# Eight gather slots, latent operands made inside the gelu loop, late tiles placed by TensorE in all three expert layers

## The diff under test

- The ring has eight slots (`RING = 8`) in all three expert layers. The first layer also treats its last two tiles as late.
- `route` zeroes all result rows itself: POOL clears a tile `zeros`, and SP stores it in four DMAs ahead of the tokens. The indirect DMAs with zeros are gone.
- `gelu_experts` makes the latent operands in its loop (`LatentOperands`, class in place of a function): POOL at tiles 10 and 12, DVE at 16 and 20, PE at 19, ACT at 18 and 20, the spreading of keys and the last of the values on DVE between the results of the last tiles. Its combine is in the same block. Its onehots are made at j = 5 and 6. 58 idle matmuls stand at the end of PE's part.
- The combine of the first layer adds the two rows of a token, and scales them once (`add_equal`).
- Statistics come in halves of four tiles, with a power of four columns each; users wait for the half that they need. This holds for every stage that normalises.
- `gated_experts`: two PSUM banks for turned slots; the expert's index is read one tile ahead; the onehots are made at j = 4 and 6; where the inner width is 256, two idle matmuls stand in each of the first 21 tiles, and the banks are cleared and the first late tile placed inside the loop.
- Several SBUF tiles share one (`shared`), and `scores_rhs` is common to three attentions.

```diff
-        for t in range(NT):
-            self.stats_of_tile(dve, t)
-        self.join_stats(dve)
+        for half in range(2):
+            for t in range(4 * half, 4 * half + 4):
+                self.stats_of_tile(dve, t)
+            self.join_half(dve, half)
...
     def gpsimd(self, pool):
         pool.wait_ge(self.keep.half_made, 1)
-        pool.wait_ge(self.var_ready, 1)
-        pool.tensor_tensor(self.rstd[:], self.var_eps[:], self.keep.neg_half[:, 0:NT], ALU.pow)\
-            .then_inc(self.rstd_ready, 1)
+        for half in range(2):
+            of = slice(4 * half, 4 * half + 4)
+            pool.wait_ge(self.var_ready, half + 1)
+            pool.tensor_tensor(self.rstd[:, of], self.var_eps[:, of], self.keep.neg_half[:, of], ALU.pow)\
+                .then_inc(self.rstd_ready, 1)
...
@@ route, SP @@
+                if routes.late:
+                    rows_of = routes.results[FIRST_ROW:SPARE, :].rearrange("(p a t) d -> p a t d", p=P, a=4)
+                    sp.wait_ge(sem["zeros_set"], 1)
+                    for n in range(4):
+                        sp.dma_start(rows_of[:, n], zeros[:]).then_inc(sem["rows_zeroed"], 16)
                 sp.wait_ge(sem["xn_ready"], NT)
...
@@ move_tiles @@
-        if j == AHEAD - 1 and routes.late:
-            pool.memset(zeros[:], 0.0).then_inc(sem["zeroed"], 1)
-            pool.wait_ge(sem["zeroed"], 1)
-            for late in range(TILES - routes.late, TILES):
-                pool.indirect_dma_start(routes.results, bass.IndirectOffsetOnAxis(ap=routes.row_of[:, late:late + 1], axis=0),
-                                        zeros[:], None).then_inc(keep.zeros_scattered, 16)
...
@@ gelu_experts, PE, in the loop and behind it @@
                     kernels.tensor(pe, j)
+                    latent.tensor(pe, j)
...
-                layer3(j, 1)
-                layer3(j + 1, 0)
+                layer3(j, 1, expert_index(pe, routes, j))
+                pe.wait_ge(latent.sem["k_kept"], 1)
+                pe.wait_ge(latent.sem["v_kept"], 2)
+                for bank in combine.late:
+                    pe.matmul(bank.rearrange("p (t k) -> p t k", k=P), keep.iota[:, 0:1].to_broadcast([P, P]),
+                              keep.iota[:, None, :].to_broadcast([P, 4, P]), start=True, stop=False, skip_group_check=True)
+                layer3(j + 1, 0, expert_index(pe, routes, j + 1))
+                for n, late_tile in enumerate(late_tiles):
+                    pe.wait_ge(sem["onehot_made"], n + 1)
+                    pe.wait_ge(sem["result_kept"], late_tile + 1)
+                    for t in range(NT):
+                        mm = pe.matmul(combine.late[t // 4][:, (t % 4) * D:(t % 4 + 1) * D], onehot[:, n, t, :],
+                                       results[:, late_tile % RING, :], start=False, stop=(n == late - 1),
+                                       skip_group_check=True)
...
+                idle_matmuls(pe, keep, ps_x, 58)
...
@@ gelu_experts, DVE, behind the loop @@
                 for n in range(j - 2, TILES):
-                    keep_result(n, n % AHEAD, n // AHEAD)
+                    if n > j - 2:
+                        latent.spread_keys(dve, n - j + 1)
+                    if n == j:
+                        latent.spread_keys(dve, B - 1)
+                    if n == j - 1:
+                        latent.finish_values(dve)
+                    keep_result(n, n % RING, n // RING)
...
@@ gated_experts, PE @@
                 for j in range(TILES):
                     up(j + 1)
-                    if j:
-                        turn_slots(j + 2)
-                    down(j)
-                pe.wait_ge(sem["gated_ready"], late_tiles[0] + 1)
-                clear_late()
-                for n in range(LATE):
+                    if own_late_banks and j < late_tiles[0]:
+                        idle_matmuls(pe, keep, combine.late[0], 2)
+                    turn_slots(j + 2)
+                    down(j, e)
+                    if j + 1 < TILES:
+                        e = expert_index(pe, routes, j + 1)
+                    if own_late_banks and j == late_tiles[0]:
+                        clear_late()
+                    if own_late_banks and j > late_tiles[0]:
+                        place(j - 1 - late_tiles[0])
+                if not own_late_banks:
+                    pe.wait_ge(sem["gated_ready"], late_tiles[0] + 1)
+                    clear_late()
+                for n in range(late - 1 if own_late_banks else 0, late):
                     place(n)
...
@@ Combine, first layer @@
+        def add_equal(dve):
+            for b in range(B):
+                dve.wait_ge(self.loaded[b], 16)
+                dve.tensor_tensor(self.mine[:, 2 * b:2 * b + 2, 0, :], self.mine[:, 2 * b:2 * b + 2, 0, :],
+                                  self.mine[:, 2 * b:2 * b + 2, 1, :], ALU.add).then_inc(self.added, 1)
+            for b in range(B):
+                dve.wait_ge(self.added, b + 1)
+                scaled(dve, b, self.mine[:, 2 * b:2 * b + 2, 0, :], self.added)
+            for b in range(B):
+                dve.wait_ge(self.late_made, 1 + b // 2)
+                dve.wait_ge(self.added, B + b + 1)
+                scaled(dve, b, late_rows(b), self.done)
+                if b:
+                    weighted_stats(dve, b - 1)
+            weighted_stats(dve, B - 1)
...
@@ LatentOperands, its part on PE @@
+    def tensor(self, pe, j):
+        sem, ps = self.sem, self.ps
+        if j == 19:
+            pe.wait_ge(*self.ps_free)
+            pe.wait_ge(self.w.loaded, 112)
+            pe.matmul(ps[:, 0, 0:B * C], self.w.wk[:], self.keep.ctx_t[:], start=True, stop=True).then_inc(sem["k_made"], 1)
+            pe.wait_ge(sem["ctx_doubled"], 1)
+            for b in range(B):
+                mm = pe.matmul(ps[:, 1, b * D:(b + 1) * D], self.ctx_twice[:, b, :, :].rearrange("p e k -> p (e k)"),
+                               self.w.wv[:], start=True, stop=True)
+            mm.then_inc(sem["v_made"], 1)
```

More of the change, by code:

```diff
@@ L821, in _ @@
                 pool.tensor_scalar(centring[:], keep.identity[:], -1.0 / P, None, ALU.add).then_inc(sem["centring_made"], 1)
+                if routes.late:
+                    pool.memset(zeros[:], 0.0).then_inc(sem["zeros_set"], 1)
                 pool.memset(ones[:], 1.0).then_inc(sem["tables_set"], 1)
@@ L1022, in move_tiles @@
     if routes.late:
-        for u in range(AHEAD):
+        for u in range(RING):
             pool.wait_ge(keep.scattered[u], routes.scatters_after[u])
-        pool.wait_ge(keep.zeros_scattered, routes.zeros_after)
         pool.drain()
@@ L1043, in gelu_experts @@
     with Scope(nc, name) as s:
-        slots, slots_t = s.sb("slots", [P, AHEAD, D]), s.sb("slots_t", [P, 2, P])
+        slots, slots_t = s.sb("slots", [P, RING, D]), s.sb("slots_t", [P, 2, P])
         own1, own2 = s.sb("own1", [P, 2, chunks, P]), s.sb("own2", [P, 2, chunks, hidden])
         act1, act2 = s.sb("act1", [P, 2, chunks, P]), s.sb("act2", [P, 2, chunks, P])
-        results = s.sb("results", [P, AHEAD, D])
+        results = s.sb("results", [P, RING, D])
         ps = s.psum("ps", [P, 6, 512])
         kernels = ConvKernels(s, keep, conv_weights, taps)
+        latent = LatentOperands(s, keep, *next_operands, kernels.ps, (kernels.sem["taps_ready"], 2))
+        combine.late, combine.late_made = [kernels.ps[:, n] for n in range(2)], s.sem("late_made")
+        late = routes.late
+        late_tiles = list(range(TILES - late, TILES))
+        row_of, second = s.sb("row_of", [P, late]), s.sb("second", [P, late])
+        second_i, onehot = s.sb("second_i", [P, late], U32), s.sb("onehot", [P, late, NT, P])
+        distance = s.sb("distance", [P, late, NT])
         ps_x, ps_y = ps[:, 0], ps[:, 1]
@@ L1058, in _, with beside @@
             def _(pool):
-                move_tiles(pool, keep, sem, routes, slots, results, 8, kernels.gpsimd)
+                def beside(pool, j):
+                    kernels.gpsimd(pool, j)
+                    latent.gpsimd(pool, j)
+                move_tiles(pool, keep, sem, routes, slots, results, 8, beside)
             block.sync(load_ahead)
@@ L1231, in _ @@
             def _(pool):
-                move_tiles(pool, keep, sem, routes, slots, results, 7, zeros=zeros)
+                move_tiles(pool, keep, sem, routes, slots, results, 7)
             @block.tensor
@@ L1359, in _, with late_distances, mark @@
                 first = late_tiles[0]
+                def late_distances():
+                    steps.add(dve.tensor_copy(row_f[:], routes.row_of[:, first:TILES]))
+                    steps.wait(dve)
+                    steps.add(dve.tensor_tensor(token_f[:], row_f[:], second[:, first:TILES], ALU.add))
+                    steps.wait(dve)
+                    steps.add(dve.tensor_scalar(row_f[:], token_f[:], 0.5 / NT, -1.0 / NT, ALU.mult, ALU.add))
+                    steps.wait(dve)
+                    for n in range(late):
```

(24 more changed lines are left out.)

430 lines of the change are left out of this document (222 added, 208 removed).

## The program it belongs to

```python
x = x + tanh(g_xattn[l]) * attention_l(layernorm(x), ctx)
x = x + tanh(g_ffn[l]) * ffn_l(layernorm(x))
```

## The kernel as it stood

| | us |
|---|---|
| shown runs, median of 3 | 766.62 (763.84 to 767.48) |
| profiled execution | 755.09 |
| its span, first to last instruction | 753.3 |
| PE, DVE, ACT, POOL busy in the span | 644.7, 398.0, 319.4, 241.7 |
| gelu experts, about | 200 to 345 |
| operands and combine, about | 350 to 367 |
| gated experts 2 with combine, about | 433 to 517 |
| gated experts 3 with combine, about | 680 to 753 |

### One profiled run, no edit

One profiled execution on the slowest core, in us unless ns is written; L12 is line 12 of the kernel. 1 busy time (PEld: TensorE's weight loads), 2 busy tenths in 40 slices (PEclk: granted clock), 3 DMA queues, 4 the chain that ended last, 5 costly groups with the idle time before them and its releaser, 6 DMA issues. The chain is left out here.

```text
span 753.3 us, 15557 instructions
## 1 busy us (share of the span) xinstructions
PE 644.7 (86%) x5411; PEld 547.4 (73%) x5411; DVE 398.0 (53%) x1096; ACT 319.4 (42%) x891; POOL 241.7 (32%) x292
## 2 busy tenths in 40 slices
PE   5988788798899999996999899994966999887874
PEld 4657676477799999996768899993644667676753
DVE  5675448764644534434795745454745455165433
ACT  1296221694144534542195256531721344434430
POOL 2044001144344545214430266632000111026772
PEclk9999999999999999998997999997998999999998
DMA  5498000000400001002490111220000000011223
GB/s 183 156 348 315 0 1 1 1 1 2 105 25 22 24 22 28 17 12 67 188 329 5 30 41 49 51 81 3 0 1 1 3 2 2 2 30 40 54 54 102
DMA packets 29807, 45.14 MB, mean 60 GB/s; under 512 B 7666, under 2 KB 16514, under 8 KB 29474
## 3 DMA queue, kind: packets, MB, share of 16 engines
q1 hardware_dynamic: 24738, 33.99, 14.0%
q0 software_dynamic: 4416, 9.10, 4.8%
q10 hardware_dynamic: 576, 1.05, 0.4%
HBM read 37.48 MB, written 6.64 MB: 59 GB/s over the span
## 5 line engine op out<-in xcount | busy, mean ns | idle before, releaser
L1088 PE MATMUL experts_ps<-experts_act,experts_own 128*128 128x128 f32 x736 | 86.7, 276 | 0.0
L1088 PEld LDWEIGHTS experts_ps<-experts_act,experts_own 128*128 128x128 f32 x736 | 84.9, 194 | 0.0
L1135 ACT ACTIVATE experts_act<-experts_ps,experts_b 128x128 f32<-128x128 f32 x184 | 52.6, 368 | 74.2 <-PE experts_ps L1088 53.1
L1253 PE MATMUL gated_ps_in<-gated_slots_t,gated_own 128*128 128x128 f32 x552 | 71.8, 281 | 1.5 <-DVE gated_slots_t L1337 1.4
L1253 PEld LDWEIGHTS gated_ps_in<-gated_slots_t,gated_own 128*128 128x128 f32 x552 | 66.4, 195 | 3.4 <-DVE gated_slots_t L1337 2.6
L1165 DVE COPY experts_own<-experts_w 128x2048 f32 x23 | 28.2, 1225 | 58.8 <-PE experts_ps L1088 58.8
L1007 POOL DMA_INDIRECT gated_slots<-ffn_tokens,keep_ffn_token x46 | 44.7, 972 | 40.9 <-issue 30.8
L617 POOL TENSOR_TENSOR attention_e<-attention_e,core_inverse 128x1024 f32<-128x1024 f32 x16 | 31.5, 1968 | 75.7 <-DVE core_inverse L723 75.7
L1007 POOL DMA_INDIRECT experts_slots<-ffn_tokens,keep_ffn_token x23 | 36.5, 1588 | 57.2 <-PE experts_ps L1069 44.4
L1311 ACT ACTIVATE gated_own<-experts_w_in 128x1024 f32 (+1 forms) x46 | 38.7, 844 | 24.0 <-PEq L804 16.9
L1263 PE MATMUL gated_ps_y<-experts_w_out,gated_gated 128*128 x276 | 40.3, 283 | 7.7 <-issue 3.3
(11 more groups left out here) (428 smaller groups left out, 1424.6 us busy)
## 6 DMA issues: line engine op xcount, KB each, us to landing
experts_w<-in_L_ffn_W SPq DMA_DIRECT2D x1, 8192.0 KB, 38.1
experts_w_in<-in_gated_in SPq DMA_DIRECT2D x1, 4096.0 KB, 12.4
experts_w<-in_L_ffn_W SPq DMA_DIRECT2D x1, 2048.0 KB, 9.7
combine_mine<-ffn_results SPq DMA_DIRECT2D x8, 256.0 KB, 3.8
experts_w_out<-in_gated_out SPq DMA_DIRECT2D x1, 2048.0 KB, 17.0
ffn_tokens<-route_xn SPq DMA_DIRECT2D x3, 512.0 KB, 5.9
experts_w_in<-in_L_ffn_gate_w SPq DMA_DIRECT2D x1, 1024.0 KB, 19.5
experts_w_in<-in_L_ffn_up_w SPq DMA_DIRECT2D x1, 1024.0 KB, 22.0
```

Of the source, the lines that this page charges most:

```text
L1088: mm = pe.matmul(ps_2[u][:, c * P:(c + 1) * P], own2[:, u, k, c * P:(c + 1) * P], act1[:, u, k, :], start=(k == 0), stop=(k == chunks - 1))
L1135: act.activation(to[:, u, c, :], source[u][:, c * P:(c + 1) * P], ACT.Gelu, bias=bias[:, bass.ds(e * chunks + c, 1)]).then_inc(done, 1)
L1253: mm = pe.matmul(ps_in[:, j % 2, c * P:(c + 1) * P], own[:, j % 2, c, :], slots_t[:, j % 2, :], start=True, stop=True)
```

## Measured

Faster: a run takes 0.56% less time than it did.

The changed kernel takes 756.0 us (median of 20 runs, 751.6 to 761.3), the kernel before, run beside it, 760.7 (20 runs, 755.0 to 767.5): a ratio of 0.9944, 95% interval 0.9918 to 0.9970. The forecast of 757.4 holds the time, but by luck: two errors cancel. It was worked out from the three runs shown, whose 766.6 lies 5.9 above the median of the 20. And of the change it claimed -9.25 us; measured are -4.7, and in a second comparison (756.8 against 760.1, ratio 0.9974, 0.9942 to 1.0007) -3.3. Half of the gain is missing, and two profiles laid side by side show where to look.

What follows compares the result with a forecast made beforehand. PE was taken to bound the gelu and second expert layers, POOL's indirect DMAs the third. Terms -2.8 - 0.2 - 1.4 - 0.4 + 0.25 + 1.4 - 0.7 - 5.4 = -9.25 took 766.62 to 757.4 us, likeliest 754.5 to 759.5, range 753 to 762.

Steps and rivals of the forecast that it cites:

- Gelu exit, -5.4: From layer 3 of tile 21 to the first latent normalisation: PE's order sets the end, 361.96 in place of 367.39, -5.4 us.
- The other chain: At the gelu exit, scatter, loads, adds, statistics and power, estimated to end at 356.2, 5.4 us before PE's end.
- Third layer, -2.8: Third expert layer: without memset and two zero scatters, POOL's saturated queue starts 2.81 us sooner, all reaching the end; -2.8.
- DVE's two-input operation did not hold POOL up: Read from a gather beside the onehots taking 0.96 us, against a mean of 0.97; the skill's opposite statement was set aside.
- LoRA norm, -1.4: Statistics by halves: the last four normalisations in the LoRA norm end at 81.8 in place of 83.23, -1.4 us.
- The operands after it, +0.25: Second operands stage, DVE busy 19.7 of 22 us: one more tensor_scalar from the statistics by halves costs +0.25 us.
- Gelu loop, +0.7: PE's new matmuls at j = 19 cost +1.4 us; part of a PE wait at 227.17 comes back, -0.7.
- DVE's new work: Rival: DVE's added work stalls PE in the gelu loop, up to 5 us, giving 762.4; chance 0.12.
- Second layer, -0.2: Second expert layer, PE-bound: the third slot turning leaves the way of the second "up", -0.2 us.
- Its combine, -0.4: Combine of the second layer: with statistics by halves only the second power is left at the end, -0.4 us.
- Routings, 0: Zeroing result rows in the routings costs 0, at worst 1 us in each of three; statistics by halves there also 0.
- more than forecast: Rival: PE enters the latent attention and gated layers without a pause, and block-end gaps go; another -3, 754.4; chance 0.12.

## Looking back

### Why the prediction was right, and where it was not

- *What bounds the kernel:* right in every stage. Taking idle matmuls from the third layer did nothing; taking them from the gelu exit gave the 7.2 us by which they outlasted the power.
- *Gelu exit, -5.4:* -5.44, from 25.93 to 20.49. The idle matmuls took 13.12, reckoned were 13.11. The other chain was put 1.7 us too late: the power ended 13.0 us after layer 3 of tile 21, against 14.7. (The -4.3 for a half-clock start should read -4.5: 14.05 in place of 13.11.)
- *Third layer, -2.8:* -1.95. The two scatters and the memset gave what was reckoned; the failed step is "all of it reaches the end" together with "DVE's two-input operation did not hold POOL up". The change moves the onehots into the loop, beside POOL's saturated queue, and an issue that begins inside one waits for its end: 0.8 us for the one of 1.78. Where the issues fall otherwise, the held ones are others: without the layer's idle matmuls two, of 1.26 and 1.44, with four slots two, of 1.60 and 1.74; always the onehot's end plus 0.84 to 0.87. The earlier trace rows misled: that gather began 0.10 before the end of the first onehot and 0.02 before the start of the second, so it had next to nothing to wait for. The interference that the prediction set aside for this row is what the traces show. At the gelu exit it held the scatter of tile 20 to 1.70, which cost nothing behind the 58 idle matmuls.
- *LoRA norm, -1.4:* -1.67. The operands after it, +0.25: from the first statistic to the attention's first minimum 22.48 us in place of 22.26, and 22.25 with the statistics in one piece: +0.22.
- *Gelu loop, +0.7:* from the first turning to layer 3 of tile 21 it is 137.92 and 137.83 against 136.43 and 137.13. Against the second profile of before, which had a low stretch as long in that loop's first tiles (206 to 213), it is +0.75. DVE's new work did not reach PE.
- *Second layer, -0.2:* +0.14. *Its combine, -0.4:* from the last scatter to the first causal normalisation it is 18.96 and 17.77 before and 17.67 to 18.79 with the change; a gain of 0.4 is not to be seen in that. The sum below takes -0.25. *Routings, 0:* 0, by the run without zero stores.

These sum to -5.44 - 1.95 - 1.67 + 0.22 + 0.75 + 0.14 - 0.25 = -8.2 us, one less than forecast, and that one is mostly the held issue. The larger step that failed is the sum itself, which took every stage behind the change as it was. The latent attention got 2.2 us or more longer, in ten of eleven profiles, by time at the lower clock. The rival "more than forecast" had argued the reverse, that PE comes into it without a pause and gains 3. Before, a stretch at the lower level fell into PE's pause and the matmuls that nobody waited for the earlier trace rows; with the pause gone the exit is at 1.00, and the attention has the lower level for some 16 us in place of 10. That the one stretch became the other is a reading and not shown: with no idle matmuls at the exit PE pauses again, for 6.61 us, and the attention is no shorter (52.49). What is shown is the use of a pause with idle matmuls behind it: without these the kernel before is slower too. With the 2.2 the sum is -6.0; the medians show -4.7 and -3.3. The 1 to 3 us between lie within what the causal attention (143 to 152 in the same code) and the routings shift from one execution or version to the next; whether the change makes low stretches there likelier is open, three profiles of before being too few.

Routing 1 took 16.97 and 18.55 us in two executions of the kernel before, whose ends lie 5.2 us apart, 0.7%: more than the whole change is worth. The Trainium skill ("TensorE: Matmul & The Clock Gate", Part 1: The HAM clock gate) says that how many matmuls of a kernel run before the clock rises varies from run to run. Our two profiles of before agree in kind, with low stretches at other places; the two of the changed kernel are almost alike. The Trainium skill also calls the penalty of that ramp less than 1% of a typical kernel. The 0.7% here is the difference of two executions and not that penalty; between two versions as close as these it is not little.

### What to carry to other kernels

Idle matmuls that keep the clock up are work on PE's queue: when the chain beside them gets shorter, cut them to the new chain, or they take the gain (here 7.2 of 12.6 us). When a pause of TensorE goes, look at the granted clock of the stage behind it too: here that stage gave back 2.2 us. Before work is moved into a loop, ask what it will run beside: a onehot of 1.2 us, with room on its own engine, held up the DMA issues of another that had none. And profile each kernel twice before stages are compared; a stage whose code is the same but whose granted clock differs says nothing of the change.

### What was not expected of the hardware

- The same causal attention took 142.8 to 152.5 us with the granted clock of one 28 us stretch at 1.00 to 0.68.
- A kernel's pattern of clock can repeat almost exactly (the changed kernel's two profiles, each stage to 0.1 us), so a repeated profile of one version is no sample of all that it can do.
- An indirect DMA issue on GpSimd that began inside a onehot or a key spreading of VectorE (1.2 us, 128x1024 f32, two inputs) ended 0.84 to 0.87 us after it, in all of 60 cases, and took up to 1.8 us in place of 0.97. Beside the copies of the weights (L1165 and L1199, 1.2 us, one input) 67 issues took 1.4 to 1.9.
- 1 MB of plain zero stores beside a routing cost nothing that could be measured, while two indirect scatters of 128 rows cost 2.6 us of GpSimd's queue.
